# A vision tower with two retention and mixture stages on one core: ScalarE makes all eight copies of a layer's queries and keys into their stacks

## The chip, the core and the metric

The kernel runs on one core of one Trainium2 chip. A core has TensorE (PE in the profile, with its weight loads as PEld), VectorE (DVE), ScalarE (ACT), GpSimd (POOL) and SyncE (SP), each of which takes its own instructions in order and waits for the others through semaphores. Matrix products land in PSUM (`ps`, eight banks); the other engines copy or combine them into SBUF, and TensorE reads its operands from there. The metric is the device time of one execution, in microseconds (us); less is better.

## What is computed

64 images of 3 x 224 x 224 become 64 x 197 tokens of width 128. They pass two transformer layers, a retention layer, a mixture of 8 experts, an attention layer and a second mixture of 8 experts. The change lies in the attention of the two transformer layers:

```python
def _block(x, ln1w, wqkv, wo, ln2w, wg, wu, wd):
    h = rmsnorm(x, ln1w)
    qkv = (h @ wqkv.T).reshape(Bx, Tx, 3, N_HEADS, D_HEAD)      # 8 heads of 16
    q, k, v = jnp.moveaxis(qkv, 2, 0)
    attn = jnp.einsum('bthd,bshd->bhts', q, k) * scale
    attn = jax.nn.softmax(attn, axis=-1)
    out = jnp.einsum('bhts,bshd->bthd', attn, v).reshape(Bx, Tx, C)
    x = x + out @ wo.T
    h2 = rmsnorm(x, ln2w)
    return x + jax.nn.silu(h2 @ wg.T) * (h2 @ wu.T) @ wd.T

x = _patch_embed(images, conv_w, conv_b, cls_token, pos_emb)
x = _block(x, ...layer 0)
x = _block(x, ...layer 1)
h = rmsnorm(x, ln_f)
h = h + retention(layernorm(h))
h = h + mixture(layernorm(h))          # 8 experts, the best two of each token
h = h + attention(layernorm(h))
h = h + mixture(layernorm(h))
```

## The kernel before

**Stages.** The first 3.9 ms or so of the span are the tower: embedding, both transformer layers, retention and the routing to the first mixture. After it come the first mixture, the attention stage, the second mixture and the last sum; the change doesn't touch those. The tower takes images in pairs (396 columns: two images of 198). A pair has its own *lane*, 0 or 1: its own SBUF tiles and its own four PSUM banks. One body of the tower's loop brings two pairs forward, one per lane, half a pair apart: while lane 1 ends its pair (layer 1, retention), lane 0 begins its own (embedding, layer 0), and later the other way round. There is a first body, then 15 bodies of the same order, and a last short one.

**What sets the order.** Each lane's work is a chain of steps (`norm`, `qkv`, `maxima`, `heads`, `proj`, `ff`, `ret_in`, `ret`, `tail`). `TURNS["loop"]` is a string of digits that says from which chain the next step comes; every engine walks the same list of steps and issues its own part of each. So the order on each engine is fixed, and an instruction that waits holds up everything behind it on its engine, of both lanes.

**The steps around the change.** `qkv` has four parts. Part 0: TensorE makes queries and keys (L588), ScalarE copies them to `high` (L779), VectorE makes what rounding left over, `low` (L909). Part 1: eight matmuls with `place_rows` (L603, four of `high`, four of `low`) lay the heads of the queries out in four PSUM banks, tiles t = 0 to 3. Each tile is then copied to SBUF, to `qst`: tiles 0 and 2 by ScalarE (L779), tiles 1 and 3 by VectorE (L918). Part 2 does the same for the keys, in the same four banks, into `kst`; each copy also adds a column of ones or zeros (ScalarE as its bias, VectorE at L920). The keys' `high` matmul of tile t waits until the queries' tile t is out of its bank; so the four copies of the queries gate part 2. Part 3: TensorE makes the values (L610) in the bank of tile 1, after that tile of the keys is copied, and ScalarE copies them to `vp`. Every copy by ScalarE goes through one helper, so L779 is the line of all of them.

Then `maxima`: TensorE makes the scores in eight pairs of banks (L618, `kst,qst`) after all stacks and `vp` are there, VectorE reduces each to its maxima (L936), TensorE transposes those (L628) and VectorE adds them to `qst` (L928). `heads` makes the scores again, ScalarE takes the exponentials, and TensorE multiplies by the values (L661).

**The four places in a body.** Each of the 15 bodies has four `qkv`. They differ in what stands between their parts, and the rest of this document calls them by letters, with the times of the body from 1706 to 1942 us:

- **A** (from 1706.45 us), lane 1, layer 1: between the parts stand lane 0's norm and the routing of the last pair (`tail`), whose small operations VectorE does between its copies of queries and of keys.
- **B** (from 1714.49 us), lane 0, layer 0: part 1 stands between the first and the second of the four steps of lane 1's `maxima`, part 2 behind the fourth.
- **C** (from 1788.81 us), lane 0, layer 1: only lane 1's retention norm (L555 on TensorE, `eps` on VectorE, `rs` on GpSimd at L1073 and its spread at L1077) stands between the parts. TensorE's L568 of that norm comes after the second step of lane 0's `maxima`.
- **D** (from 1857.86 us), lane 1, layer 0: lane 0's norm stands between the parts; GpSimd sends eight indirect DMAs (L305) ahead of that norm's `rs`, for which TensorE's L568 waits.

The two lists of semaphores `stacked_act` and `stacked_dve` count the copies of the two engines.

Of the kernel before, what the change touches and what calls it, by code (L numbers as in the profile page):

```python
# [22 lines left out]
N = 2 * TP  # L23
# [166 lines left out]
def tower(nc, x, w, out):  # L190
# [13 lines left out]
    with ExitStack() as ctx:  # L204
# [104 lines left out]
        with ExitStack() as phase:  # L309
# [5 lines left out]
            def sem(name):  # L315
                sems.append(phase.enter_context(nc.semaphore(name)))
                return sems[-1]
# [6 lines left out]
            def make_lane(k):  # L324
# [24 lines left out]
                 lane.final) = (sem(f"norm_{n}{k}") for n in ("centered", "square", "kept", "stat", "eps", "rsqrt", "spread",  # L349
                                                              "biased", "final"))  # L350
                lane.group_spread = sem(f"group_spread{k}")
                lane.qk_mm, lane.qk_high, lane.qk_low, lane.placed, lane.stacked_act, lane.stacked_dve, lane.v_mm, lane.v_kept = (
                    sem(f"{n}{k}") for n in ("qk_mm", "qk_high", "qk_low", "placed", "stacked_act", "stacked_dve", "v_mm", "v_kept"))
                lane.sq_mm, lane.max_done, lane.max_t, lane.q_aug = (
                    sem(f"{n}{k}") for n in ("sq_mm", "max_done", "max_t", "q_aug"))
                lane.st_mm, lane.exp_done, lane.pv_mm, lane.o_kept = (
# [106 lines left out]
            def body(turns, plan, tails, pair_next, blank_next=None):  # L463
# [42 lines left out]
                with nc.Block(no_gpsimd_drain=True) as block:  # L506
# [32 lines left out]
                    def _(pe):  # L539
# [43 lines left out]
                        def qkv(L, i, part):  # L583
                            lane, o = lanes[L], occ(L, i)
                            if part == 0:
                                pe.wait_ge(lane.final, turn(L, 2 * i) + 1)
                                for j in range(2):
                                    pe.matmul(ps[:, lane.bank + 1 + j, 0:N], big[f"wqk{i}"][:, j * D:(j + 1) * D], lane.ha[:, :],  # L588
                                              start=True, stop=True).then_inc(lane.qk_mm, 1)
                                return  # L590
                            if part < 3:

                                j = part - 1
                                if j == 0:
                                    pe.wait_ge(lane.qk_low, 2 * o + 2)
                                    if i == 0 and tails[L] is not None:
                                        pe.wait_ge(pick.carried, tail_turn(L) + 1)
                                for k, half in enumerate((lane.high, lane.low)):
                                    for t in range(TILES):
                                        if j and not k:  # L600
                                            pe.wait_ge((lane.stacked_act, lane.stacked_dve)[t % 2], 4 * o + t // 2 + 1)
                                        r = slice(32 * t, 32 * t + 32)
                                        mm = pe.matmul(ps[:, lane.bank + t, 0:N], place[r, 2 * j + k, :], half[r, j, :],  # L603
                                                       start=(k == 0), stop=(k == 1), tile_position=(32 * t, 0))
                                        if k:
                                            mm.then_inc(lane.placed, 1)
                                return
                            pe.wait_ge(lane.stacked_dve, 4 * o + 3)
                            for c in range(4):
                                mm = pe.matmul(ps[0:C, lane.bank + 1, c * D:(c + 1) * D], lane.ha[:, chunk(c)],  # L610
                                               big[f"wv{i}"][:, :], start=True, stop=True)
                            mm.then_inc(lane.v_mm, 1)
# [9 lines left out]
                        def maxima(L, i, part):  # L622
# [7 lines left out]
                                    mm.then_inc(lane.max_t, 1)  # L630
                                return
                            if part == 0:
                                pe.wait_ge(lane.stacked_act, 4 * o + 4)
                                pe.wait_ge(lane.stacked_dve, 4 * o + 4)
                                pe.wait_ge(lane.v_kept, 2 * o + 2)
                            for u in (2 * part, 2 * part + 1):
                                four, c = divmod(u, 4)
# [139 lines left out]
                    def _(act):  # L777
# [17 lines left out]
                        def qkv(L, i, part):  # L795
# [4 lines left out]
                                    keep(lane.high[:, j, :], ps[:, lane.bank + 1 + j, 0:N], lane.qk_high)  # L800
                                return
                            if part < 3:
                                for t in (0, 2):
                                    act.wait_ge(lane.placed, 8 * o + 4 * (part - 1) + t + 1)
                                    keep((lane.qst, lane.kst)[part - 1][:, t, :], ps[:, lane.bank + t, 0:N], lane.stacked_act,
                                         bias=0.0 if part == 1 else col("ones_row", t % 2))
                                return
                            act.wait_ge(lane.v_mm, o + 1)
# [58 lines left out]
                    def _(dve):  # L867
# [36 lines left out]
                        def qkv(L, i, part):  # L904
                            lane, o = lanes[L], occ(L, i)
                            if part == 0:
# [2 lines left out]
                                    dve.tensor_tensor(lane.low[:, j, :], ps[:, lane.bank + 1 + j, 0:N],  # L909
                                                      lane.high[:, j, :].bitcast(F32), ALU.subtract).then_inc(lane.qk_low, 1)  # L910
                                return
                            if part == 3:
                                return
                            for t in (1, 3):
                                dve.wait_ge(lane.placed, 8 * o + 4 * (part - 1) + t + 1)
                                src, stack = ps[:, lane.bank + t, 0:N], (lane.qst, lane.kst)[part - 1]
                                if part == 1:
                                    dve.tensor_copy(stack[:, t, :], src).then_inc(lane.stacked_dve, 1)  # L918
                                else:
                                    dve.tensor_scalar(stack[:, t, :], src, col("ones_row", t % 2), None, ALU.add)\  # L920
                                        .then_inc(lane.stacked_dve, 1)

                        def maxima(L, i, part):
                            lane, o = lanes[L], occ(L, i)
# [1055 lines left out]
```

## Time and profile before

| | us |
|---|---|
| three runs | 5484.39, 5494.68, 5488.51 |
| median | 5488.51 |
| the profiled execution | 5484.56 |
| its span, from the first to the last instruction | 5482.8 |
| TensorE busy in it | 4464.1 |
| VectorE busy | 3132.9 |
| GpSimd busy | 1862.7 |
| ScalarE busy | 1596.9 |
| mean granted TensorE clock | 0.818 |

In a row of the timeline stand the start, the time from the first start to the last end of the merged instructions, the engine, the line, the operation with what it writes and reads, the shape, the count, and in brackets the idle time of that engine just before it with what ended it. In a row of the groups stand the same names with busy time and mean duration, then the idle time before all of them. One warning: the places repeat in the bodies to a few hundredths of a us, but TensorE works at one of two clocks, and rows of matmuls double their duration at the lower one.

### The profile page before, as it was taken

What the parts mean: (1) busy time and instruction counts of PE and PEld (TensorE: products, weight loads), DVE (VectorE), ACT (ScalarE), POOL (GpSimd) and SP (SyncE); (2) the same over time, 40 slices, a digit from 0 to 9 for tenths busy, and PEclk for the clock granted to TensorE, in tenths of its full rate; (3) what the DMA queues carried; (4) which work ended last, traced back from release to release, by engine and by line L of the source; (5) the groups of instructions that cost most, each with busy time, mean ns of one, the idle gap of its engine ahead of it and who ended that gap; (6) DMA issues with size and microseconds to landing.
All of it is one profiled execution on the core that took longest, in us unless ns stands there. A gap on an engine that the chain in (4) does not pass through costs nothing. (4 is left out here: it accounts for less than half of the span.)

```text
span 5482.8 us, 97563 instructions
## 1 busy us (share of the span) xinstructions
PE 4464.1 (81%) x38160; PEld 2977.7 (54%) x38160; DVE 3132.9 (57%) x8850; ACT 1596.9 (29%) x3262; POOL 1862.7 (34%) x1952
## 2 busy tenths in 40 slices
PE   3797888889888888888888798888599868786991
PEld 2454555545555555555545455554389846664881
DVE  1455555545555554555555555555344399996776
ACT  1232232223223222222323232222155422222440
POOL 1122222222222222222222312221245557777671
PEclk8878787877888877788977877787599988888995
DMA  7133121413312142221314222110055432211666
GB/s 184 16 77 76 27 71 27 91 25 75 76 27 71 27 91 46 56 74 27 75 23 91 67 36 73 27 25 8 12 168 165 144 114 74 66 46 39 192 199 215
DMA packets 248157, 414.79 MB, mean 76 GB/s; under 512 B 39852, under 2 KB 147262, under 8 KB 247678
## 3 DMA queue, kind: packets, MB, share of 16 engines
q1 hardware_dynamic: 193054, 337.64, 25.9%
q0 software_dynamic: 39168, 56.80, 3.3%
q10 hardware_dynamic: 15456, 13.76, 0.7%
q8 instruction: 325, 5.32, 0.4%
q14 instruction: 154, 1.26, 0.1%
HBM read 216.74 MB, written 191.24 MB: 74 GB/s over the span
## 5 line engine op out<-in xcount | busy, mean ns | idle before, releaser
L779 ACT ACTIVATE shared<-ps 99x396 f32<-99x396 f32 (+1 forms) x1472 | 661.8, 500 | 1498.1 <-PE ps L618 859.6
L1073 POOL TENSOR_TENSOR rs<-eps,neg_half 99x4 f32<-99x4 f32 (+1 forms) x224 | 371.4, 1658 | 1864.7 <-DVE eps L876 1863.6
L936 DVE TENSOR_REDUCE mp<-ps 99x4 f32<-99x788 f32 x512 | 468.6, 970 | 125.4 <-PE ps L618 123.9
L1230 POOL DMA_INDIRECT done_rows<-m_o,m_to_row x456 | 440.9, 967 | 288.5 <-DVE m_o L1399 167.4
L1287 PEld LDWEIGHTS ps<-m_wt,m_g 128*128 128x128 f32 x2736 | 370.3, 191 | 46.0 <-DVE m_g L1391 10.8
L1287 PE MATMUL ps<-m_wt,m_g 128*128 128x128 f32 x2736 | 378.8, 275 | 0.7 <-DVE m_g L1391 0.6
L618 PE MATMUL ps<-kst,qst 64*99 64x198 f32 x2048 | 254.9, 367 | 144.7 <-DVE mp L936 96.5
L661 PE MATMUL ps<-shared,vp 99*32 99x198 f32 (+1 forms) x4096 | 347.5, 419 | 17.7 <-ACT shared L779 17.6
L1012 DVE TENSOR_TENSOR shared<-ps,w_decay 99x396 f32<-99x396 f32 (+1 forms) x512 | 211.0, 461 | 254.0 <-PE ps L750 253.5
L305 POOL DMA_INDIRECT slot_rows<-xn_row,slot x256 | 254.9, 996 | 216.7 <-DVE slot L299 146.9
L618 PE MATMUL ps<-qst,kst 64*99 64x198 f32 x2048 | 316.9, 349 | 14.2 <-ACT shared L779 10.1
L618 PEld LDWEIGHTS ps<-qst,kst 64*99 64x99 f32 x2048 | 210.2, 212 | 206.1 <-issue 96.7
L618 PEld LDWEIGHTS ps<-kst,qst 64*99 64x99 f32 x2048 | 175.3, 232 | 255.8 <-DVE mp L936 181.3
L305 POOL DMA_INDIRECT slot_rows<-b_z_row,b_slot x256 | 273.8, 1069 | 90.7 <-issue 83.6
L555 PE MATMUL ps<-w_stat_all,shared 128*99 128x99 f32 x1536 | 198.4, 278 | 123.3 <-issue 80.7
L555 PEld LDWEIGHTS ps<-w_stat_all,shared 128*99 128x99 f32 x1536 | 171.4, 185 | 195.9 <-issue 95.3
L1091 POOL TENSOR_TENSOR two_rs<-two_eps,neg_half 99x8 f32<-99x8 f32 x32 | 52.4, 1637 | 643.8 <-DVE two_eps L1043 643.7
L401 POOL COPY packed<-img 128x392 f32<-128x392 f32 x256 | 210.9, 848 | 150.5 <-DMA img<-x_dram 128.2
L779 ACT ACTIVATE shared<-xa 128x396 f32<-128x396 f32 x160 | 85.3, 533 | 564.6 <-DVE xa L899 189.2
L568 PE MATMUL ps<-w_ident,rs 99*32 99x99 f32 x6144 | 200.7, 283 | 58.6 <-POOL rs L1073 58.2
L579 PE MATMUL ps<-packed,w_wp 128*128 128x392 f32 x512 | 194.3, 536 | 65.2 <-PEq L461 65.2
L750 PE MATMUL ps<-shared 32*99 32x396 f32 (+1 forms) x1024 | 215.6, 605 | 35.1 <-issue 35.1
(271 smaller groups left out, 9081.4 us busy)
## 6 DMA issues: line engine op xcount, KB each, us to landing
slot_rows<-blank SPq DMA_DIRECT2D x240, 412.5 KB
img<-x_dram SPq DMA_DIRECT2D x192, 196.0 KB
img<-x_dram SPq DMA_DIRECT2D x192, 189.0 KB
m_wt<-WM_dram SPq DMA_DIRECT2D x57, 578.0 KB
m_xrow<-slot_rows SPq DMA_DIRECT2D x114, 264.0 KB, 3.9
m_wt<-WM_dram SPq DMA_DIRECT2D x57, 450.0 KB, 3.5
b_back<-done_rows SPq DMA_DIRECT2D x64, 198.0 KB
c_back<-done_rows SPq DMA_DIRECT2D x64, 198.0 KB
```

Of the source, the lines that this page charges most:

```text
L305: pool.indirect_dma_start(slot_rows[m], bass.IndirectOffsetOnAxis(ap=p.slot[:, 2 * c + k:2 * c + k + 1], axis=0), rows[:, c, :], None).the ...
L401: return pool.tensor_copy(packed[:, px, :].rearrange("p (b i j) -> p (b i) j", b=2, i=SIDE), img[:, :, :, px::PATCH].rearrange("p b i j -> ...
L555: mm = pe.matmul(ps[0:C, bank_s, c * width:(c + 1) * width], lane.sq[:, chunk(c)], rhs, start=True, stop=True)
L618: mm = pe.matmul(ps[0:C, lane.bank + bank, t * TP:(t + 1) * TP], left[r, 2 * four + t, left_cols], right[r, 2 * four + t, right_cols], sta ...
L661: mm = pe.matmul(ps[32 * h:32 * h + 32, lane.bank + 2 + four, b * TP:(b + 1) * TP], lane.vp[0:rows, at:at + 32], lane.pt[0:rows, (u - 1) % ...
L750: pe.matmul(ps[0:C, lane.bank + k % 3, 0:2 * width].rearrange("p (h t) -> p h t", h=2), lane.t1[rows, chunk(2 * b + kk)], lane.qeo[rows, : ...
L779: act.activation(dst, src, func, bias=bias, scale=scale).then_inc(done, 1)
L936: dve.tensor_reduce(m, ps[0:C, at:at + 2, 0:2 * TP].rearrange("p n (h t) -> p n h t", h=2)[:, :, :, 0:T], AX.X, ALU.max, negate=True).then ...
L1012: dve.tensor_tensor(lane.rt[:, k % 3, :, 0:width], ps[0:C, lane.bank + k % 3, 0:2 * width].rearrange("p (h t) -> p h t", h=2), decay[:, st ...
L1073: pool.tensor_tensor(lane.rs[:, 0:4 * groups], lane.eps[:, 0:4 * groups], neg_half[:, 0:4 * groups], ALU.pow).then_inc(lane.rsqrt, 1)
L1230: pool.indirect_dma_start(done_rows, bass.IndirectOffsetOnAxis(ap=to_row[:, j, c:c + 1], axis=0), o[:, j % OUT_RING, c, :], None)\
L1287: mm = pe.matmul(ps[:, 6 + j % 2, c * D:(c + 1) * D], g[:, j % 2, n, c * D:(c + 1) * D], wt[:, j % RING, at_down + n * D:at_down + (n + 1) ...
```

## The change

ScalarE makes all four copies of the queries and all four of the keys, in the order of the tiles, with the same helper as before. VectorE makes none. One list of semaphores, `stacked`, takes the place of the two; the waits of TensorE are for the same tiles as before: tile t of the queries before the keys' matmul of tile t, tile 1 of the keys before the values, all eight before the maxima.

```diff
-                                            pe.wait_ge((lane.stacked_act, lane.stacked_dve)[t % 2], 4 * o + t // 2 + 1)
+                                            pe.wait_ge(lane.stacked, 8 * o + t + 1)
...
-                            pe.wait_ge(lane.stacked_dve, 4 * o + 3)
+                            pe.wait_ge(lane.stacked, 8 * o + 6)
...
-                                pe.wait_ge(lane.stacked_act, 4 * o + 4)
-                                pe.wait_ge(lane.stacked_dve, 4 * o + 4)
+                                pe.wait_ge(lane.stacked, 8 * o + 8)
...
-                                for t in (0, 2):
+                                for t in range(TILES):
                                     act.wait_ge(lane.placed, 8 * o + 4 * (part - 1) + t + 1)
-                                    keep((lane.qst, lane.kst)[part - 1][:, t, :], ps[:, lane.bank + t, 0:N], lane.stacked_act,
+                                    keep((lane.qst, lane.kst)[part - 1][:, t, :], ps[:, lane.bank + t, 0:N], lane.stacked,
                                          bias=0.0 if part == 1 else col("ones_row", t % 2))
...
-                            if part == 3:
-                                return
-                            for t in (1, 3):
-                                dve.wait_ge(lane.placed, 8 * o + 4 * (part - 1) + t + 1)
-                                src, stack = ps[:, lane.bank + t, 0:N], (lane.qst, lane.kst)[part - 1]
-                                if part == 1:
-                                    dve.tensor_copy(stack[:, t, :], src).then_inc(lane.stacked_dve, 1)
-                                else:
-                                    dve.tensor_scalar(stack[:, t, :], src, col("ones_row", t % 2), None, ALU.add)\
-                                        .then_inc(lane.stacked_dve, 1)
```

The next rows are VectorE's, at place B, in the order of the program before. `mp` are the maxima, `low` is lane 0's part 0.

```order
L909 TENSOR_TENSOR low<-ps,high 128x396 x2
L289 TENSOR_TENSOR rank<-ps,carry 99x32
L292 TENSOR_TENSOR place<-hot,rank 99x64
L294 TENSOR_TENSOR carry<-carry,ps 128x8
L296 TENSOR_REDUCE slot_f<-place 99x8
L299 CAST slot<-slot_f 99x8
L936 TENSOR_REDUCE mp<-ps 99x2x2 x2
L918 CAST qst<-ps 128x396 x2
L936 TENSOR_REDUCE mp<-ps 99x2x2 x6
L920 TENSOR_SCALAR kst<-ps,w_cols 128x396 x2
L928 TENSOR_TENSOR qst<-qst,ps 128x396 x4
```

The same piece of VectorE's order after the change:

```order
L908 TENSOR_TENSOR low<-ps,high 128x396 x2
L289 TENSOR_TENSOR rank<-ps,carry 99x32
L292 TENSOR_TENSOR place<-hot,rank 99x64
L294 TENSOR_TENSOR carry<-carry,ps 128x8
L296 TENSOR_REDUCE slot_f<-place 99x8
L299 CAST slot<-slot_f 99x8
L925 TENSOR_REDUCE mp<-ps 99x2x2 x8
L917 TENSOR_TENSOR qst<-qst,ps 128x396 x4
```

The eight reductions of lane 1 now stand together, with no copy of lane 0 among or behind them.

ScalarE's order at place C, before; `shared<-ps` is lane 1's norm, `vp` the values.

```order
L779 ACTIVATE high<-ps 128x396 x2
L779 ACTIVATE shared<-ps 128x396 x2
L779 ACTIVATE qst<-ps 128x396 x2
L779 ACTIVATE kst<-ps,w_cols 128x396 x2
L779 ACTIVATE vp<-ps 99x16x16 x2
```

And after:

```order
L778 ACTIVATE high<-ps 128x396 x2
L778 ACTIVATE shared<-ps 128x396 x2
L778 ACTIVATE qst<-ps 128x396 x4
L778 ACTIVATE kst<-ps,w_cols 128x396 x4
L778 ACTIVATE vp<-ps 99x16x16 x2
```

At each place two copies join ScalarE's row of queries and two its row of keys; nothing else on ScalarE, TensorE or GpSimd changes its order.

## Rows read from the trace of the kernel before

**Rows 1.** The page, its first part: busy us of each engine.

```profile
PE 4464.1 (81%) x38160; PEld 2977.7 (54%) x38160; DVE 3132.9 (57%) x8850; ACT 1596.9 (29%) x3262; POOL 1862.7 (34%) x1952
```

**Rows 2.** The groups of instructions: the copies into the stacks, whole span.

```profile
L779 ACT ACTIVATE qst<-ps 128x396 fp32r<-128x396 f32 x128 | 57.0, 498 | 74.1 <-PE ps L603 74.1
L918 DVE CAST qst<-ps 128x396 fp32r<-128x396 f32 x128 | 66.8, 563 | 36.5 <-PE ps L603 36.2
L779 ACT ACTIVATE kst<-ps,w_cols 128x396 fp32r<-128x396 f32 x128 | 68.6, 586 | 115.9 <-PE ps L603 115.9
L920 DVE TENSOR_SCALAR kst<-ps,w_cols 128x396 fp32r<-128x396 f32 x128 | 74.6, 624 | 17.9 <-PE ps L603 17.9
```

**Rows 3.** The timeline of VectorE at place B.

```profile
1713.76 1.86 DVE L936 TENSOR_REDUCE mp<-ps 99x4 f32<-99x788 f32 x2
1715.54 1.04 DVE L918 CAST qst<-ps 128x396 fp32r<-128x396 f32 x2
1716.49 5.39 DVE L936 TENSOR_REDUCE mp<-ps 99x4 f32<-99x788 f32 x6
1721.85 1.17 DVE L920 TENSOR_SCALAR kst<-ps,w_cols 128x396 fp32r<-128x396 f32 x2
```

**Rows 4.** The timeline of TensorE at place B.

```profile
1717.51 0.43 PE L618 MATMUL ps<-kst,qst 64*99 64x198 f32 x4 [1.41 <-DVE mp L936]
...
1721.94 1.58 PE L628 MATMUL ps<-w_ident,mp 99*128 99x99 f32 x8 [0.15 <-DVE mp L936]
1723.32 1.92 PE L610 MATMUL ps<-w_wv,ha 128*99 128x128 f32 x8
```

**Rows 5.** The timeline of all engines at place C.

```profile
1788.81 0.89 ACT L779 ACTIVATE qst<-ps 128x396 fp32r<-128x396 f32 x2 [0.26 <-PE ps L603]
1788.84 1.05 DVE L918 CAST qst<-ps 128x396 fp32r<-128x396 f32 x2 [0.75 <-PE ps L603]
...
1790.07 5.42 POOL L1073 TENSOR_TENSOR rs<-eps,neg_half 99x32 f32<-99x32 f32 x1 [5.73 <-DVE eps L876]
1790.43 1.07 ACT L779 ACTIVATE kst<-ps,w_cols 128x396 fp32r<-128x396 f32 x2 [0.73 <-PE ps L603]
1790.46 1.17 DVE L920 TENSOR_SCALAR kst<-ps,w_cols 128x396 fp32r<-128x396 f32 x2 [0.48 <-PE ps L603]
...
1791.15 1.12 PE L610 MATMUL ps<-w_wv,ha 128*99 128x128 f32 x8 [0.59 <-DVE kst L920]
...
1793.58 3.63 DVE L936 TENSOR_REDUCE mp<-ps 99x4 f32<-99x788 f32 x4 [1.95 <-PE ps L618]
...
1796.22 0.89 PE L568 MATMUL ps<-w_ident,shared 99*32 99x99 f32 x32 [0.30 <-POOL shared L1077]
...
1797.18 0.63 DVE L888 SCALAR_TENSOR_TENSOR shared<-shared,w_cols,ps 128x396 f32<-128x396 f32 x1
```

**Rows 6.** The timeline at place D.

```profile
1857.98 1.08 POOL L305 DMA_INDIRECT slot_rows<-xn_row,slot  x1 [5.85 <-DVE slot L299]
1858.41 0.76 PEld L603 LDWEIGHTS ps<-high,place_rows 32*128 32x128 f32 x4 [0.91 <-ACT qst L779]
...
1867.09 0.98 POOL L305 DMA_INDIRECT slot_rows<-xn_row,slot  x1 [0.30 <-issue]
1868.09 1.05 POOL L1073 TENSOR_TENSOR rs<-eps,neg_half 99x4 f32<-99x4 f32 x1
...
1869.20 1.55 PE L568 MATMUL ps<-w_ident,rs 99*32 99x99 f32 x32 [2.18 <-POOL rs L1073]
```

**Rows 7.** The timeline at place A: the keys of VectorE, and the values.

```profile
1710.65 1.16 DVE L920 TENSOR_SCALAR kst<-ps,w_cols 128x396 fp32r<-128x396 f32 x2
...
1711.32 1.12 PE L610 MATMUL ps<-w_wv,ha 128*99 128x128 f32 x8 [1.22 <-DVE kst L920]
```

**Rows 8.** Busy time by stretch, two bodies; after POOL's stands the clock.

```profile
2184.00:2424.00 240.00, 206.07 (x1934) 125.42 (x1930) 128.72 (x303) 66.04 (x147) 57.77 (x59) 0.78 0.27 56
...
2898.00:3130.00 232.00, 197.33 (x1942) 119.21 (x1946) 128.61 (x303) 66.07 (x148) 58.07 (x58) 0.83 0.28 56
```

More of the change, by code:

```diff
@@ L351, in make_lane @@
                 lane.group_spread = sem(f"group_spread{k}")
-                lane.qk_mm, lane.qk_high, lane.qk_low, lane.placed, lane.stacked_act, lane.stacked_dve, lane.v_mm, lane.v_kept = (
-                    sem(f"{n}{k}") for n in ("qk_mm", "qk_high", "qk_low", "placed", "stacked_act", "stacked_dve", "v_mm", "v_kept"))
+                lane.qk_mm, lane.qk_high, lane.qk_low, lane.placed, lane.stacked, lane.v_mm, lane.v_kept = (
+                    sem(f"{n}{k}") for n in ("qk_mm", "qk_high", "qk_low", "placed", "stacked", "v_mm", "v_kept"))
                 lane.sq_mm, lane.max_done, lane.max_t, lane.q_aug = (
```

## The prediction, made before the changed kernel ran

> **What bounds the kernel now.** I read the page's busy times first: TensorE is busy 81% of the span, VectorE 57%, ScalarE 29% [rows 1]. ScalarE has room, so its 256 extra copies cost nothing as work. But a share can't tell more, since every engine takes both lanes' steps in one fixed order: what counts is who waits for the copies at each of the four places of a body. So I read the groups for the price of a copy [rows 2], and then the timeline of one body at each place [rows 3 to 7]. The reader is to look at the brackets of TensorE's rows: at B they name VectorE's maxima (`mp`), at C VectorE's keys, at D ScalarE's queries and then GpSimd's `rs`, at A VectorE's keys in three bodies of 15. The other bodies repeat these rows to a few hundredths.
>
> **The copies alone.** ScalarE's 128 copies of queries take 498 ns each and VectorE's 563; of keys 586 and 624 [rows 2]. So 256 copies, 141.4 us, leave VectorE (66.8 + 74.6) and ScalarE gets 128 x 0.498 + 128 x 0.586 = 139 us. Neither moves the end by itself. What matters is that two engines copied at once and one now copies in a row. In a pair on ScalarE the second comes 0.39 us behind the first for queries (0.89 less 0.50) and 0.485 behind for keys (1.07 less 0.585) [rows 5, 2]. Four queries take 0.50 + 3 x 0.39 = 1.67 us; before, the last was ready 1.08 us after ScalarE's start (0.03 later start, 1.05 long). Tile 3 of the queries is 0.59 late. Of the keys, tile 1 is ready after 1.07 us instead of 0.03 + 0.62 = 0.65: 0.42 late; all four take 2.04.
>
> A rule of the Trainium skill speaks against the change: "ScalarE: Activation LUTs", section "Rules for kernel authors", says that additions and the like belong on VectorE rather than ScalarE. The rows show the opposite for these copies out of PSUM, by 65 and 38 ns [rows 2], and they decide. Were ScalarE only as quick as VectorE's rows (pairs of 1.05 and 1.17), tile 3 would be ready after about 2.0 us and tile 1 of the keys after 1.17, and C below would cost 0.4 to 0.5 us more, about +7 us in 15 bodies.
>
> **Place B: a gain.** VectorE's two copies of lane 0's queries stand between the second and third reduction of lane 1. The third starts at 1716.49 instead of 1715.54, where the copy starts: 0.95 us [rows 3]. TensorE is ahead of it: it waits 1.41 us for maxima before it may make the fifth pair's scores [rows 4]. After the change all eight reductions run on end to end. TensorE's transposes (L628) wait for the last of them, and the values follow without a gap [rows 4], so both lanes move: -0.95 us. VectorE's copies of keys behind the reductions go too, but TensorE's transposes are what the next step waits for, so they give nothing more to the chain (0 to -0.1). ScalarE's own copies are covered: it stands idle from the queries to the keys, and the values come 1.47 us after the keys' start (1723.32 less 1721.85) [rows 3, 4] against 1.07 needed. Fifteen bodies: -14.3 us. Bounds per body: -0.85 and -1.05.
>
> **Place C: a loss.** Between queries and keys TensorE has only the short L555, and the keys' tile 3 already waits for the copies. So tile 3 passes its 0.59 us on. Then the values wait 0.59 us for VectorE's tile 1 of the keys [rows 5]; they get another 0.42. They start 1.01 us late, and end (1.07 + 0.07 + 1.12 = 2.26) after ScalarE's fourth copy of the keys (2.04), so `vp` is not held up further. The maxima start 1.0 late. Is that hidden by lane 1's norm, whose `rs` takes GpSimd 5.42 us? TensorE's L568 has 0.30 us of slack against it; but VectorE's next step of that norm, L888, starts at 1797.18, just as its four reductions end (1793.58 + 3.63 = 1797.21) [rows 5]. These move by 1.0, and L888 with them. `eps` on VectorE is no longer behind the copies and `rs` comes some 0.1 earlier, which now nobody waits for. So both lanes lose 1.0 us: +15.2 us in 15 bodies. Bounds per body: +0.75, if 0.25 of slack is found, and +1.1.
>
> **Place D: covered.** The same chain: TensorE waits 0.91 us (its weight load) for the queries, and now 0.59 more; the values come about 0.9 us late. Also ScalarE's squares for lane 0's norm stand behind four copies and come 0.8 later, and so does `eps`. But GpSimd is at its eight sends, the last at 1867.09, and takes up `rs` only at 1868.09; TensorE waits 2.18 us for it in front of L568 [rows 6]. The sends start from slots that were made before D. So the 0.9 us disappears in the 2.18. I take 0, bounds 0 and +0.2. Without that cover it would cost 0.9.
>
> **Place A: about nothing.** In three bodies the values wait 1.22 us for VectorE's keys, which stand behind the routing's small operations [rows 7]; that wait goes. But lane 0's `high` copies on ScalarE now stand behind four keys rather than two, and VectorE's `low`, the slots and lane 1's first reduction follow; only some 0.2 us is left. In the 12 others TensorE reaches the values as soon as it can; there, tile 3 of the queries can hold up TensorE by up to 0.25 us in the bodies in which L603 comes early. I take 0, bounds -0.2 and +0.25 per body.
>
> **Outside the 15 bodies** are four more: three in the first and one in the last. Three of them have neither a reduction to free nor GpSimd's sends for cover and cost 1.0 each as at C; the other has its values far behind its copies, and I give it 0.3. Sum +3.3, bounds +2 and +4.
>
> **Sum**, against the profiled execution of 5484.56 us (span 5482.8): -14.3 + 15.2 + 0 + 0 + 3.3 = +4.2 us, so 5488.8. That execution lies 4 us under the median of 5488.51; on the median's scale 5492.7, say 5493. The bounds together, not all at one end: about -8 to +11.
>
> **The clock** is what I can't sum. Two bodies of the same instructions took 240 us at a granted clock of 0.78 and 232 at 0.83 [rows 8], the levels being 1.2 and 2.4 GHz: 1.6 us for each hundredth. The change takes idle time from TensorE at B and adds some at C and D, so a shift of half a hundredth either way is possible, 0.8 us a body, 12 in all. The Trainium skill, "TensorE: Matmul & The Clock Gate", section "HAM oscillation — how this bites in real kernels", has it that idle gaps put the engine back to half clock; the two bodies differ in that way, but no row here ties one gap to one fall.
>
> **Rivals.**
> - *C is covered* (faster). If lane 1's GpSimd step of 5.42 us hid the loss at C, only B's gain and the outer cost would stand: -14.3 + 3.3 = -11, 5477. For it: L568 does wait for GpSimd. Against it: the slack is 0.30 against 1.0, and L888 has none [rows 5]. A clock higher by half a hundredth gives the same, 5481. Together 0.13.
> - *D is not covered* (slower). GpSimd's `rs` would have to come earlier than the late TensorE, from a slack under 0.9 us on. Then D costs 0.9 x 15 = 13.5 more: 5506. The wait of 2.18 us speaks against it [rows 6]. 0.04.
> - *B's gain is lost* (slower): another wait takes its place before the lanes meet again, say for `vp` or for the sends of GpSimd. Then 15.2 + 3.3 = +18.5: 5507. The unbroken run from reductions to transposes to values speaks against it [rows 3, 4]. 0.05.
> - *The clock falls* (slower): the idle time added at C and D starts stretches at 1.2 GHz sooner. Half a hundredth gives +12, 5505. 0.08.
>
> **How the numbers follow.** The forecast has 0.70, the faster rival 0.13, the three slower ones 0.17. A measurement of this kernel tells about 0.2%, 11 us, from no change. The forecast's +4 is inside it, its bounds about so too: same 0.70, faster 0.13, slower 0.17. The range takes in -11 and, of the slower cases, those to about +18: 5477 to 5508.
>
> **What would show it.** In the trace after: ScalarE's queries and keys in rows of four, 1.67 and 2.04 us. At B eight reductions with no gap, and the stretch from the first of them to the transposes 0.95 us shorter. At C the values 3.35 us after the first copy of queries instead of 2.34, and L888 1.0 later. At D TensorE's wait for `rs` 1.3 us instead of 2.2, and L568 unmoved against the first copy of queries. VectorE's busy time 141 us less, ScalarE's 139 more. Mean clock within half a hundredth of 0.818. The prediction fails if L888 at C moves by much less than 1.0, if bodies differ by their clock more than by these places, or if the gain at B meets a wait that I haven't seen.

## The result: 0.98% slower, at a lower clock

| | before | after |
|---|---|---|
| three executions, us | 5484.39, 5488.51, 5494.68 | 5530.58, 5543.03, 5547.89 |
| median, us | 5488.51 | 5543.03 |
| ratio, 95% interval | | 1.0098 [1.0071, 1.0126] |
| profiled execution (span), us | 5484.56 (5482.8) | 5547.89 (5545.9) |
| mean granted clock in it | 0.818 | 0.802 |

The forecast was 5493 in a range of 5477 to 5508; the time came out 35 us above the range.

The first part of the page after, busy time by engine:

```profile
PE 4562.8 (82%) x38160; PEld 3031.1 (55%) x38160; DVE 3002.5 (54%) x8594; ACT 1709.9 (31%) x3518; POOL 1868.3 (34%) x1952
```

VectorE lost 130 us against [rows 1] and ScalarE gained 113. But TensorE, to which the change gives no instruction, is busy 98.7 us longer with the same 38160. That is the first sign of where the 63 us between the two spans lie. The copies, in the groups of instructions:

```profile
L778 ACT ACTIVATE kst<-ps,w_cols 128x396 fp32r<-128x396 f32 x256 | 130.3, 592 | 86.6 <-PE ps L603 84.8
L778 ACT ACTIVATE qst<-ps 128x396 fp32r<-128x396 f32 x256 | 107.4, 505 | 75.4 <-PE ps L603 75.4
```

One copy takes what it took in [rows 2] (505 for 498 ns, 592 for 586). The busy time of 256 is less than 256 times that, since copies in a row overlap.

### The four places after

Place B, timeline of all engines, start and length in us (lane 0's first copy of queries at 1747.94):

```profile
1747.20 7.18 DVE L925 TENSOR_REDUCE mp<-ps 99x4 f32<-99x788 f32 x8
1747.94 1.68 ACT L778 ACTIVATE qst<-ps 128x396 fp32r<-128x396 f32 x4 [1.35 <-PE ps L603]
...
1754.31 2.04 ACT L778 ACTIVATE kst<-ps,w_cols 128x396 fp32r<-128x396 f32 x4 [4.70 <-PE ps L603]
...
1754.44 1.58 PE L628 MATMUL ps<-w_ident,mp 99*128 99x99 f32 x8 [0.15 <-DVE mp L925]
```

The eight reductions run end to end in 7.18 us. From their start to TensorE's transposes it is 7.24 us; before it was 1721.94 less 1713.76, 8.18 [rows 3, 4]. That is 0.94 shorter, 0.95 was forecast. ScalarE's rows last 1.68 and 2.04 us, forecast 1.67 and 2.04, and nothing at B waits for them.

Place C, the same view:

```profile
1822.57 1.68 ACT L778 ACTIVATE qst<-ps 128x396 fp32r<-128x396 f32 x4 [0.26 <-PE ps L603]
...
1825.04 2.04 ACT L778 ACTIVATE kst<-ps,w_cols 128x396 fp32r<-128x396 f32 x4 [0.79 <-PE ps L603]
...
1826.17 2.02 PE L610 MATMUL ps<-w_wv,ha 128*99 128x128 f32 x8 [0.84 <-ACT kst L778]
...
1832.23 1.55 PE L568 MATMUL ps<-w_ident,shared 99*32 99x99 f32 x32
...
1833.85 0.63 DVE L887 SCALAR_TENSOR_TENSOR shared<-shared,w_cols,ps 128x396 f32<-128x396 f32 x1 [0.49 <-PE ps L568]
```

The values start 3.60 us after the first copy; 2.34 before [rows 5], 3.35 forecast. But look at lengths: L610 lasts 2.02 us where it took 1.12, L568 1.55 where it took 0.89. TensorE is at 1.2 GHz here, where in [rows 5] it was at 2.4. So L887 comes 11.28 us after the first copy, not 8.37 + 1.0.

Place D:

```profile
1894.90 1.68 ACT L778 ACTIVATE qst<-ps 128x396 fp32r<-128x396 f32 x4 [2.79 <-PE ps L603]
...
1898.24 1.12 PE L610 MATMUL ps<-w_wv,ha 128*99 128x128 f32 x8
...
1905.16 1.05 POOL L1062 TENSOR_TENSOR rs<-eps,neg_half 99x4 f32<-99x4 f32 x1
1906.26 1.55 PE L568 MATMUL ps<-w_ident,rs 99*32 99x99 f32 x32 [1.25 <-POOL rs L1062]
```

The values are 3.34 us behind the first copy, some 0.9 late, yet L568 stands at 11.36 where it stood at 11.34 [rows 6]. TensorE's wait for GpSimd shrank from 2.18 to 1.25 us. The delay is covered as forecast.

### Where the 63 us are

The busy time by stretch, first the 14 bodies that lie between the first and the last place A in one, then single ones; the figure behind POOL's is the granted clock. Before:

```profile
273.16:3608.03 3334.87, 2850.58 (x26968) 1725.07 (x26968) 1804.30 (x4228) 922.56 (x2046) 812.68 (x812) 0.80 0.27 57
...
1706.45:1942.24 235.79, 199.18 (x1933) 119.68 (x1932) 128.59 (x302) 65.73 (x147) 58.09 (x58) 0.83 0.27 58
```

And after:

```profile
283.63:3658.87 3375.24, 2928.04 (x26968) 1766.99 (x26968) 1690.47 (x4004) 1021.23 (x2270) 814.17 (x812) 0.78 0.27 56
...
1495.21:1737.55 242.34, 210.42 (x1930) 127.14 (x1934) 120.74 (x286) 72.98 (x162) 58.16 (x58) 0.77 0.27 55
1737.55:1979.94 242.39, 210.38 (x1930) 127.11 (x1934) 120.73 (x286) 72.99 (x163) 58.18 (x58) 0.77 0.27 56
...
2221.71:2457.82 236.11, 203.26 (x1930) 122.09 (x1930) 120.55 (x286) 72.80 (x163) 58.15 (x58) 0.81 0.28 57
```

The 14 bodies take 40.4 us more, TensorE is busy 77.5 us more in them with the same 26968 matmuls. Before, bodies wander from 231.8 to 241.8 us, 238.2 in the mean; after, seven in a row lie between 242.2 and 242.5, and six of them agree in TensorE's busy time to 0.25 us. Only two of the 14 last 236.1, and the last one 238.5. The rest of the 63 us: 10.5 ahead of the first place A of these bodies, 12.2 in the last bodies and the stages behind.

One body by place, from A to B, B to C, C to D, D to the next A. Before (the body of [rows 3 to 6], 235.8 us long and so shorter than the mean):

```profile
1706.45:1714.45 8.00, 6.17 (x79) 4.33 (x75) 7.46 (x35) 3.50 (x10) 3.20 (x7) 1.00 0.63 253
1714.49:1788.81 74.32, 66.90 (x717) 41.11 (x718) 42.61 (x70) 27.00 (x61) 17.09 (x18) 0.86 0.22 74
1788.81:1857.86 69.05, 61.23 (x517) 35.32 (x517) 38.40 (x107) 16.23 (x35) 13.79 (x13) 0.73 0.29 39
1857.86:1942.24 84.38, 64.86 (x621) 38.92 (x624) 40.08 (x92) 18.99 (x42) 24.01 (x20) 0.86 0.26 39
```

And after:

```profile
1737.55:1747.94 10.39, 9.75 (x79) 7.15 (x79) 5.70 (x31) 5.39 (x13) 3.19 (x7) 0.61 0.64 255
1747.94:1822.57 74.63, 68.56 (x717) 42.23 (x718) 40.65 (x66) 28.76 (x64) 17.15 (x18) 0.82 0.21 66
1822.57:1894.90 72.33, 64.93 (x517) 37.78 (x517) 36.37 (x103) 17.99 (x40) 13.80 (x13) 0.67 0.29 38
1894.90:1979.94 85.04, 67.13 (x618) 39.95 (x622) 38.02 (x88) 20.85 (x47) 24.04 (x20) 0.85 0.27 39
```

Most of the time is added where the clock is lower: 2.4 us from A to B (0.61 for 1.00), 3.3 from C to D (0.67 for 0.73), of which C's wait is 1.0. The first ten us of C, before and then after:

```profile
1788.81:1798.81 10.00, 6.15 (x80) 4.62 (x80) 7.47 (x13) 3.04 (x7) 6.04 (x2) 0.91 1.17 129
```

```profile
1822.57:1832.57 10.00, 7.36 (x49) 5.34 (x53) 3.03 (x5) 4.80 (x11) 6.04 (x2) 0.58 1.16 121
```

A mean clock of 0.91 over ten us, from levels of 1 and 0.5, means 1.8 us at 1.2 GHz, and 0.58 means 8.4 us: before, the clock falls at the end of these ten us, after, some 2 us into them. ScalarE's copies at C are not needed for that early fall: in a kernel below that has all the others but leaves C as it was (all_but_c), bodies of 238.3 us show it too, in the same ten us:

```profile
1305.13:1315.13 10.00, 7.71 (x74) 5.92 (x74) 5.95 (x9) 3.04 (x7) 6.04 (x2) 0.58 1.17 121
```

### The profile page after: what moved, and what is told of

Its sections match the earlier page's. It is cut to its first block and busy times, and to the rows that moved or that the text cites. A ratio compares the mean times of both kernels' runs of the same rounds, so it can differ in the third digit from the quotient of the medians.

```text
span 5545.9 us, 97563 instructions
## 1 busy us (share of the span) xinstructions
PE 4562.8 (82%) x38160; PEld 3031.1 (55%) x38160; DVE 3002.5 (54%) x8594; ACT 1709.9 (31%) x3518; POOL 1868.3 (34%) x1952
## 3 DMA queue, kind: packets, MB, share of 16 engines
q14 instruction: 153, 1.25, 0.1%
## 5 line engine op out<-in xcount | busy, mean ns | idle before, releaser
L660 PE MATMUL ps<-shared,vp 99*32 99x198 f32 (+1 forms) x4096 | 360.3, 434 | 14.5 <-ACT shared L778 14.5
L618 PE MATMUL ps<-kst,qst 64*99 64x198 f32 x2048 | 267.6, 382 | 123.8 <-DVE mp L925 74.7
L579 PE MATMUL ps<-packed,w_wp 128*128 128x392 f32 x512 | 209.6, 570 | 64.8 <-PEq L461 64.8
L738 PE MATMUL ps<-shared,rv 98*32 98x100 f32 (+1 forms) x2048 | 229.1, 378 | 10.0 <-DVE shared L1001 10.0
```

What stands on the lines that cost most here:

```text
L618: mm = pe.matmul(ps[0:C, lane.bank + bank, t * TP:(t + 1) * TP], left[r, 2 * four + t, left_cols], right[r, 2 * four + t, right_cols], sta ...
L660: mm = pe.matmul(ps[32 * h:32 * h + 32, lane.bank + 2 + four, b * TP:(b + 1) * TP], lane.vp[0:rows, at:at + 32], lane.pt[0:rows, (u - 1) % ...
L738: mm = pe.matmul(ps[32 * m:32 * m + 32, lane.bank + 3, b * TP + first:(b + 1) * TP], lane.rv2[0:KROWS[kk], h, 2 * b + kk, 32 * m:32 * m + 32],
```

## The experiments

Theory 1, formed on these rows: the waits are as forecast, and the loss is the clock. Its rivals: the waits cost more than forecast (C above all); the idle time that TensorE has at C brings the fall; or any time that is added to a body brings it. Each ratio is to executions of the kernel before on the same chip.

**One place alone.** Place B alone (lane 0, layer 0) put into the kernel before; then C alone, with `MOVED = ((0, 1),)`; then all but C, with `((0, 0), (1, 0), (1, 1))`:

```diff
+MOVED = ((0, 0),)
...
-                                for t in (0, 2):
+                                for t in range(TILES) if (L, i) in MOVED else (0, 2):
...
-                            if part == 3:
+                            if part == 3 or (L, i) in MOVED:
                                 return
```

> Only lane 0's layer 0 (place B, 16 times) has all eight copies on ScalarE. Theory 1 (the waits changed as predicted, about +4 us in all, and the rest of the +54.5 us is TensorE's granted clock: bodies that fall into a slower pattern): from the first reduction of lane 1 to its transposes 0.95 us less in each body, and the total 14 us under the kernel before if the clock's patterns mix as they did, so 5475, 5460 to 5490; time at half clock in the tower within 60 us of the 1488 of before. Theory 2 (ScalarE's extra copies hold up something at every place, some 3 us a body at the same clock): a quarter of the loss, 5500 or more.

> Only lane 0's layer 1 (place C, 16 times) has all eight copies on ScalarE. Theory 1: values at C 3.35 us after the first copy of queries instead of 2.34, +15 us by waits; and if the added idle time at C is what brings TensorE's clock down sooner, bodies of 240 us and more with over 100 us at half clock, and 5530 to 5560 in all. Theory 2: 5500 to 5510, with the clock as before.

> All eight copies on ScalarE at places A, B and D, four and four at C. Theory 1: without C's idle time the gain at B stays, 5475, and at most 5490, half-clock time as before. Theory 2: three quarters of the loss, about 5530.

Measured: B alone 1.0007 [0.9984, 1.003], C alone 0.9995 [0.9975, 1.0014], all but C **0.9908** [0.9881, 0.9936], 5448.98 against 5507.43 us. Neither theory's times were met: B alone should have given 5460 to 5490 us and gave 5506.04, C alone 5500 or more and gave 5499.01, all but C 5475 or more. Neither B nor C alone moves the total clear of the noise, and yet the three places without C beat both kernels. TensorE and ScalarE at C in c_only, from the first copy at 1797.52:

```profile
1797.52 1.68 ACT L780 ACTIVATE qst<-ps 128x396 fp32r<-128x396 f32 x4 [0.25 <-PE ps L604]
...
1799.73 2.04 ACT L780 ACTIVATE kst<-ps,w_cols 128x396 fp32r<-128x396 f32 x4 [0.54 <-PE ps L604]
...
1800.86 1.12 PE L611 MATMUL ps<-w_wv,ha 128*99 128x128 f32 x8 [0.99 <-ACT kst L780]
```

The values come 3.34 us behind the first copy, 1.00 later than in [rows 5]: the wait is there, as forecast, and still the total doesn't move. In all_but_c many bodies repeat too, but in another measure:

```profile
1458.47:1690.62 232.15, 199.18 (x1933) 120.14 (x1932) 123.10 (x290) 70.81 (x159) 58.15 (x59) 0.82 0.27 60
1690.62:1922.77 232.15, 199.10 (x1933) 120.18 (x1934) 122.53 (x290) 70.82 (x159) 57.98 (x58) 0.82 0.28 56
```

Bodies of 232.1 us at 0.82, against 242.3 at 0.77: ten us apart, of which the copies at C can hold back one. Not all bodies are of these two kinds: in all_but_c five of the 14 last 236.2 to 241.8 us.

**Time added at a body's end.** VectorE clears an unused tile at the end of its walk, in each of 17 bodies, in the kernel after and in the kernel before:

```diff
+            idle = sba("idle", [D, 2048])
...
+                        dve.memset(idle[:, :], 0.0)
```

> The changed kernel with one memset on VectorE at the end of each of the 17 bodies, about 1.76 us by the 938 ns of 1056 elements in the trace; nothing else waits for it but the end of the body. Theory 1 (13 of 15 bodies last the same 242.3 us, so they stand in step with the granted clock): the added 1.76 us aren't simply added; the bodies take another pattern, or absorb it, and the total moves by something other than +30 us, by -60 to +15. Theory 2: +30 us, 5573.

> The kernel before with the same memset of 1.76 us at the end of each of 17 bodies, which in the changed kernel cost far more than its 30 us. Clock theory: the bodies' length sets at which point of the clock's changes each next body starts, so the cost is again not 30 us, anything from 0 to 90. Wait theory: 30 us, 1.0055 of the kernel before.

The group of the added instruction in after_pad; the row in before_pad has the same numbers:

```profile
L1055 DVE MEMSET idle<- 128x2048 f32 x17 | 30.0, 1765 | 6.4 <-issue 6.4
```

Measured: 1.0197 [1.0158, 1.0236] on the kernel after, 1.0112 [1.0079, 1.0144] on the kernel before. The 30.0 us that are added are 0.55%; the kernel before pays 1.1%, twice as much, without any change at C, the kernel after 1.0 to 1.3%. For after_pad both theories missed (-60 to +15 us, and +30); before_pad lies in the clock theory's 0 to 90. So here a body that gets longer at its end loses clock as well, in either kernel. In before_pad, two bodies:

```profile
761.96:1004.37 242.41, 205.83 (x1930) 124.41 (x1934) 130.63 (x303) 66.07 (x146) 58.02 (x58) 0.79 0.27 56
1004.37:1250.77 246.40, 210.75 (x1930) 128.22 (x1934) 130.91 (x303) 66.07 (x146) 58.02 (x58) 0.76 0.26 54
```

**TensorE kept at work at C.** The kernel after, with one more product of TensorE ahead of the keys and one ahead of the values at C; its result is overwritten unused:

```diff
+                            if part > 1 and (L, i) == (0, 1) and 1 in plan[1]:
+                                pe.wait_ge(lanes[1].kept, 2)
+                                pe.matmul(ps[:, lanes[1].bank, 0:N], big["cen_group"][:], lanes[1].t1[:, :], start=True, stop=True)
```

> The changed kernel, in which TensorE does one more 128x396 product (of lane 1's retention norm, into a bank that nobody reads) before the keys' matmuls and one before the values at place C, while it would wait for ScalarE's copies; two such of 0.8 us each at full clock, in 15 bodies. They add nothing to the result. Clock theory (TensorE's idle time at C brings the fall to 1.2 GHz sooner): with TensorE kept at work there, C has 37 to 41 us at half clock again instead of 47.8, bodies of 232 to 239 us instead of 242.3, and 5440 to 5490 in all, though the copies wait as before. Wait theory (ScalarE's copies hold up the chain and the clock only follows): 5540 to 5560, no better than the changed kernel.

Measured: 1.0089 [1.0054, 1.0124]. TensorE at C and VectorE's L890 (L887 of after), from the first copy at 1798.27:

```profile
1798.90 0.91 PE L593 MATMUL ps<-shared,w_cen_group 128*128 128x396 f32 x2
...
1800.55 0.93 PE L593 MATMUL ps<-shared,w_cen_group 128*128 128x396 f32 x2
1801.61 1.12 PE L613 MATMUL ps<-w_wv,ha 128*99 128x128 f32 x8
...
1808.17 0.62 DVE L890 SCALAR_TENSOR_TENSOR shared<-shared,w_cols,ps 128x396 f32<-128x396 f32 x1 [0.49 <-PE ps L568]
```

At C it did what it should: the values run at full clock (1.12 us, not 2.02), L890 stands at 9.90 us and not at 11.28. The total didn't follow, nor did the 5440 to 5490 us come that this theory forecast: the mean clock of this execution is 0.807, that of a repeat of the kernel after (below) 0.807 as well. What C got back was at 1.2 GHz elsewhere: from D to the next A the clock is 0.80 to 0.82 in six of the 14 bodies, where in the kernel after it is 0.85 or 0.86 in all. The two products also take time of their own: L890 would stand at 8.37 + 1.0 = 9.37 by the wait alone. Theory "idle TensorE at C" falls as the cause of the total.

**C by halves.** The kernel after, with the old two and two for C's queries only, then for C's keys only, with `SPLIT = ((0, 1, 2),)`:

```diff
+SPLIT = ((0, 1, 1),)
...
-                                for t in range(TILES):
+                                for t in (0, 2) if (L, i, part) in SPLIT else range(TILES):
...
+                            if (L, i, part) not in SPLIT:
+                                return
```

> All copies on ScalarE but for C's queries, which are two and two as before; C's keys are ScalarE's. The values at C should come 0.42 us later than before, not 1.01. Clock theory: half the idle time of the change at C; somewhere between the 5449 of four and four at C and the changed kernel's 5543, 5450 to 5500 if the queries' wait is what matters. Wait theory: 0.42 x 15 = 6 us over 5449.

> All copies on ScalarE but for C's keys, which are two and two as before; C's queries are ScalarE's. The values at C should come 0.59 us later than before. Clock theory: if the queries' wait is what brings the clock down, near the changed kernel, 5500 to 5540; else near 5449. Wait theory: 0.59 x 15 = 9 us over 5449.

Measured: 0.9987 [0.9962, 1.0011] and 1.006 [1.0034, 1.0087]. The values at C come 2.75 and, at full clock, 2.94 us behind the first copy, 0.41 and 0.60 later than in [rows 5], as forecast, and both totals (5480.91 and 5519.97 us) lie where the clock theory put them. With all_but_c and after that makes 0.9908, 0.9987, 1.006, 1.0098 for a delay at C of 0, 0.4, 0.6 and 1.0 us. These are from three chips; on one chip all_but_c and after stand at 0.992 and 1.0065 (the repeats below). So one us at C, some 15 us in 15 bodies and a little more outside, costs 75 us there (1.4%), and 1.9% by 0.9908 and 1.0098, which are from two chips.

**Is it the place or the length?** All but C with a shorter clearing, of 1060 elements, which the group shows as 17 times 942 ns, 16.0 us; and three kernels more, two repeats and one part: all_but_c again, the kernel after again, and A and B alone (`MOVED = ((0, 0), (1, 1))`).

```diff
+            idle = sba("idle", [D, 1060])
...
+                        dve.memset(idle[:, :], 0.0)
```

> Four and four at C, all on ScalarE elsewhere, and a memset of 0.94 us on VectorE at the end of each of 17 bodies: the changed kernel's extra time of C, 1.0 us, laid at the end of the body instead. Place theory (a wait inside C is what sets TensorE's clock falls): 16 us over all but C, 5465, ratio 0.994. Length theory (what counts is how long a body lasts against the times at which the clock changes, wherever the added time lies): the ratio of the changed kernel, about 1.005 to 1.012.

> The kernel with four and four at C and all eight on ScalarE elsewhere, once more and in more rounds, as the version that beats both: 0.991 of the kernel before, 0.986 to 0.995.

> The changed kernel again, beside the others on this chip: 1.010 of the kernel before, 1.007 to 1.013. If the clock's patterns are an accident of one chip or one start, nearer to 1.00.

> All eight on ScalarE at A and B, four and four at C and D. D was free in the 15 bodies, so by the waits this differs from all but C only in the first body, 1 us less: 5448. If the clock makes the difference, anything between 5440 and 5500; then D's copies, which no wait shows, matter through it.

Measured: all_but_c_pad 0.9989 [0.9962, 1.0016], all_but_c_again 0.992 [0.989, 0.995], after_again 1.0065 [1.0039, 1.009], a_b_only 0.9941 [0.992, 0.9962]. The 0.94 us at the end of a body took 0.7 to 0.8% from all_but_c, where the same length at C took 1.4 to 1.9%. So length alone, put elsewhere, brings about half of C's loss; the result lies between what the place theory (0.994) and the length theory (1.005 to 1.012) forecast, and meets neither.

**Waits and clock apart.** Each execution has a time and a mean clock, 149 of them for 12 kernels on three chips (without the three of the result). In the 62 of the kernel before, from 5459 to 5525 us, the clock runs from 0.824 down to 0.809, and the two go together: 38 to 43 us for each 0.01, by chip. One common slope, fitted to the differences within each kernel on each chip, is 41 us for each 0.01, and executions scatter about it by 5 us. The chips differ too: the kernel before has means of 5504.7, 5486.9 and 5495.7 us on them. So each kernel is set against the executions of before on its own chip, and its difference splits into a part of the clock and a part at equal clock:

```
kernel             executions   clock less before's   time less before's, us: all   by clock   at equal clock
b_only                     10             -0.0040                          +3        +16              -14
a_b_only                    9             +0.0031                         -40        -13              -27
all_but_c                  11             +0.0048                         -48        -20              -28
c_split_queries            10             -0.0012                          -5         +5              -10
c_split_keys                9             -0.0104                         +32        +43              -11
after (the repeat)          6             -0.0100                         +34        +41               -7
c_only                     10             +0.0050                          -7        -21              +14
after_fill                  4             -0.0105                         +47        +43               +4
all_but_c_pad              10             -0.0026                          -4        +11              -15
before_pad                  4             -0.0085                         +62        +35              +28
after_pad                   4             -0.0198                        +113        +82              +31
```

The scatter alone leaves 3 to 5 us of doubt in each row of the last column. Some of it is as the waits would have it: B -14, C +14, after less all_but_c +20 for C again, the clearing of 16.0 us +14, that of 30.0 us +28 on before. The halves of C don't add up: +18 and +18, where their waits make 6 and 9 us in 15 bodies. The slopes of single kernels with nine or more executions lie between 38 and 47, but for 33 and 53; taking 38 or 47 moves the row of after to -4 or -13, and that of C to +12 or +17. So the split is an estimate, and the mean clock is not all that counts: two bodies of the kernel before, both at 0.81, differ by 4.4 us.

```profile
2423.89:2658.77 234.88, 200.71 (x1934) 121.95 (x1937) 128.60 (x302) 65.80 (x147) 57.69 (x58) 0.81 0.28 55
2658.77:2898.04 239.27, 203.10 (x1932) 122.50 (x1932) 128.79 (x302) 65.74 (x147) 58.07 (x58) 0.81 0.28 58
```

The column by clock doesn't add up at all: C alone raises the clock, A, B and D together raise it too, and with C they lower it by a hundredth.

**The same wait after the same clock.** The traces say more than the means. Some bodies of before and of c_only ran alike from A to C, so that C's wait is what differs in the next stretch. From B to C and from C to D, a pair of such bodies, before and c_only (A to B took 10.35 and 10.36 us):

```profile
1481.93:1554.28 72.35, 65.21 (x717) 40.34 (x718) 42.36 (x70) 26.82 (x61) 17.07 (x18) 0.86 0.22 69
1554.28:1622.41 68.13, 60.63 (x517) 35.53 (x517) 38.44 (x107) 16.24 (x36) 13.78 (x13) 0.72 0.31 41
```

```profile
1487.04:1559.44 72.40, 65.23 (x718) 40.35 (x718) 42.40 (x70) 26.82 (x61) 17.11 (x18) 0.86 0.22 70
1559.44:1630.85 71.41, 63.85 (x517) 37.06 (x517) 36.36 (x103) 17.98 (x40) 13.79 (x13) 0.69 0.28 38
```

And another pair (A to B 8.43 and 8.44 us):

```profile
3138.23:3212.45 74.22, 66.60 (x717) 41.10 (x718) 42.62 (x70) 26.97 (x61) 17.07 (x18) 0.86 0.23 77
3212.45:3285.02 72.57, 65.23 (x517) 38.58 (x517) 38.73 (x107) 16.24 (x36) 13.79 (x13) 0.67 0.30 38
```

```profile
3153.62:3227.83 74.21, 66.60 (x717) 41.09 (x718) 42.63 (x70) 26.96 (x61) 17.11 (x18) 0.86 0.23 74
3227.83:3300.04 72.21, 64.33 (x517) 37.44 (x517) 36.63 (x103) 17.98 (x39) 13.80 (x13) 0.69 0.29 38
```

The same wait of 1.0 us makes the stretch 3.28 us longer in the first pair, with the clock lower (0.69 for 0.72), and 0.36 us shorter in the second, with the clock higher (0.69 for 0.67). c_only has bodies that end in either stretch (71.4 or 72.2 us), which fits its unmoved total. Between all_but_c and after the pairs are of the first kind. Behind the same stretch of 71.43 us at 0.88 from B to C, the one from C to D in all_but_c, then in after:

```profile
1770.45:1838.61 68.16, 60.67 (x517) 35.55 (x517) 38.47 (x107) 16.22 (x36) 13.78 (x13) 0.72 0.29 40
```

```profile
2779.46:2850.87 71.41, 63.86 (x517) 37.02 (x517) 36.35 (x103) 17.99 (x40) 13.79 (x13) 0.69 0.29 38
```

Behind one of 74.6 us at 0.82 it takes 69.16 (0.70) and 72.33 (0.67). That is 3.2 us a body for 1.0 us of wait, 48 us in 15 bodies, of the 75 us that C costs between these two kernels.

## Why the prediction was wrong

- **The copies.** Right: rows of four in 1.68 and 2.04 us. ScalarE's busy time rose by 113 us and not 139, since copies in a row overlap, which the forecast used for the waits but not for the busy sum; VectorE's fell by 130, not 141. Neither touches the end.
- **B, -0.95 us.** Right in the row (0.94), and b_only at equal clock gives -14 us, -14.3 forecast, within some 4 us either way.
- **C, +1.01 us.** Right as a wait, in the row of c_only (1.00); +14 and +20 us at equal clock, +15.2 forecast. What the forecast didn't have is that this wait moves the clock behind it: +3.3 us or -0.4 us in the stretch to D, by the pairs above.
- **D, 0.** Right: L568 at 11.36 for 11.34; all_but_c less a_b_only, on one chip, gives 0.
- **A, 0.** Nearly right by the rows, not by the split, and the two are not reconciled. The forecast counted three bodies of 15 in which the values wait for VectorE's keys; the trace before has four, of 1.46, 1.22, 1.12 and 1.62 us, and in a_b_only two such waits of 0.24 and 0.30 us are left. That is up to 5 us in an execution, 0.3 us a body, where the bound was 0.2. The split puts 13 us between b_only and a_b_only. Yet bodies of the two at the same clock last alike (b_only, then a_b_only), and the profiled executions, reckoned by their clocks of 0.813 and 0.826 (60.2 us apart, 53 of it clock), leave 7 us:

```profile
756.36:994.66 238.30, 205.17 (x1933) 124.75 (x1937) 126.93 (x298) 67.72 (x150) 58.14 (x58) 0.79 0.28 57
```

```profile
1447.03:1685.30 238.27, 205.13 (x1933) 124.78 (x1937) 124.84 (x294) 69.36 (x154) 57.87 (x58) 0.79 0.27 54
```

- **The sum of the waits, +4.2.** At equal clock after stands at -7 us, by an estimate good to some 5 us: somewhat better than forecast. The forecast's bounds of -8 to +11 don't come out of its own terms: all taken at one end, these give -5.5 and +14.5.
- **The clock: the step that failed.** The forecast said that the clock "is what I can't sum", took "a shift of half a hundredth either way" and 1.6 us a body for each hundredth, 12 us in all, and gave "the clock falls" 0.08. Both terms were too small. The shift was 1.6 hundredths in the profiled pair (0.818 to 0.802) and 1.0 in the means on one chip; a hundredth costs 41 us, not 24. That is 1.6 x 41 = 66 us by the clock, less 7 at equal clock: 59 of the 63 us. The clock fell as that rival says, but its reason, that the idle time added at C and D brings the fall, is not what the runs show: c_only adds the wait at C and its clock rises by 0.005; D's delay costs nothing; and in after the clock falls 2 us into C as it does in bodies of all_but_c, whose copies at C are those of before.

The error in method is plain in [rows 8]: two bodies of the same instructions were 8 us apart, and before had bodies all over that span. If the same code may fall to either side of 8 us a body, 120 us in 15, a change that shifts waits by a microsecond may settle which side more of them fall to. The range should have been made from that spread, not from half a hundredth.

The Trainium skill, "TensorE: Matmul & The Clock Gate", section "HAM oscillation — how this bites in real kernels", reckons a throttled stretch as half lost, and puts its start down to TensorE's idle gaps. The first is near: 0.01 of mean clock is 2% of the span at 1.2 GHz, 110 us, and costs 41, so 0.37 us for each us rather than 0.5. The second the runs don't bear out one gap at a time: after_fill filled the gaps at C and stands 0.0105 under before, where after stands 0.0100 under it; b_only took 0.95 us of waiting away in each body and lost 0.0040; c_only added 1.0 us of it and gained 0.0050.

**What stays open** is why the clock falls and rises where it does, and so why a body settles in one measure or the other. all_but_c runs most bodies in 232.0 to 232.7 us at 0.82, after most in 242.3 at 0.77, before wanders between 231.8 and 241.8. The repeat of after has eight of 14 bodies of 242.0 to 242.4 us and five of 235.4 to 239.5, so one kernel changes measure too. The runs show that time added at a body's end lowers the clock in three kernels (before, after, all_but_c), that at C it weighs about double in all_but_c, and that added to before at C it did the reverse. The pairs of bodies show that what a wait costs depends on the clock that the body arrives with. No rule is drawn from that.

**The best version** is all_but_c: ScalarE makes all eight copies at A, B and D, the engines share them at C. 0.9908 and, again, 0.992 [0.989, 0.995], 57 and 41 us faster than before in the means on the same chips.

## What to carry to other kernels

- Where one edit is made at several places of a loop, ask at each of them who waits; a place where the second engine's copy is on the path can cost what the others gain, and leaving it out may be the better kernel, here by 75 us.
- Before forecasting a change of a few us, look how far bodies of the same instructions differ, and take time against clock over many executions: here 41 us for a hundredth, with a shift of a hundredth or more from an edit of one us. Compare variants on one chip, at equal clock to estimate what the edit did, and at the real one to see what it is worth; then pair bodies of two traces that ran alike up to the edit, and read the cost from the next stretch.
- An added instruction of known length is a cheap probe: 30 us added cost 62 us on the kernel before, 28 of them at equal clock.

## What was not expected of the hardware

- A loop of nearly 2000 matmuls, five engines and DMAs can repeat to some 0.2 us for several bodies at 242.3 or at 232.1 us, with the same granted clock in each, where the same loop with other waits wanders over 10 us.
- One wait of 1.0 us at C made the next stretch 3.28 us longer in one body and 0.36 us shorter in another, of the same two kernels.
- 16 us of added VectorE time cost 37 us (all_but_c_pad less all_but_c in the means on one chip), 30 us cost 62 on before.
- Products that kept TensorE at work gave the values at C their full clock, and moved the total by no more than 0.25% (1.0089 for 1.0098 and 1.0065), less than the intervals.
- ScalarE copies 128x396 from PSUM in 505 ns and VectorE in 563 [rows 2], and ScalarE's further copies in a row come 0.39 us apart.
